# Graph layer of a two-layer model: order of the language rows, halves of the kernel row, and place of the next element's transposes

**Profile.** One profiled execution on the slowest core, in us unless ns is written; L12 is line 12 of the kernel. 1 busy time (PEld: TensorE's weight loads), 2 busy tenths in 40 slices (PEclk: granted clock), 3 DMA queues, 4 the chain that ended last, 5 costly groups with the idle time before them and its releaser, 6 DMA issues. The chain is left out here.

```text
span 6912.3 us, 360569 instructions
## 1 busy us (share of the span) xinstructions
PE 6344.5 (92%) x146088; PEld 5127.8 (74%) x146088; DVE 4918.2 (71%) x26672; ACT 2881.1 (42%) x11293; POOL 229.9 (3%) x1035
## 2 busy tenths in 40 slices
PE   5999999999999999999999999999997899999999
PEld 4888888888888888888888888888886455555555
DVE  6777777777777777777777777777776565666666
ACT  1444444444444444444444444444443233333333
POOL 0000000000000000000000000000000000000000
PEclk6555555555555555555555555555555999999999
DMA  1000000000000000000000000000001011101111
GB/s 62 4 22 4 22 4 22 4 22 4 22 10 15 22 4 22 4 22 4 22 4 22 4 22 4 22 4 22 22 4 73 19 35 34 37 26 38 38 38 34
DMA packets 64512, 140.40 MB, mean 20 GB/s; under 512 B 7360, under 2 KB 7360, under 8 KB 63168
## 3 DMA queue, kind: packets, MB, share of 16 engines
q1 hardware_dynamic: 63168, 119.57, 5.5%
HBM read 85.99 MB, written 33.55 MB: 17 GB/s over the span
## 5 line engine op out<-in xcount | busy, mean ns | idle before, releaser
L560 PEld LDWEIGHTS psum<-mem,w1m_hi 128*128 128x128 f16 x32768 | 1864.0, 104 | 511.7 <-ACT mem L357 443.5
L560 PE MATMUL psum<-mem,w1m_hi 128*128 128x24 bf16 x32768 | 1973.1, 181 | 260.9 <-DVE mem L397 207.6
L560 PEld LDWEIGHTS psum<-hid,w2t_hi 128*128 128x128 f16 x32768 | 1907.0, 104 | 377.4 <-DVE hid L500 362.3
L560 PE MATMUL psum<-hid,w2t_hi 128*128 128x24 bf16 x32768 | 2040.6, 183 | 92.1 <-DVE hid L500 17.3
L560 PE MATMUL psum<-hid,w2t_lo 128*128 128x24 bf16 x32768 | 2022.2, 181 | 12.3 <-issue 11.8
L560 PE MATMUL psum<-mem,w1m_lo 128*128 128x24 bf16 x32768 | 1976.0, 181 | 4.3
L560 PEld LDWEIGHTS psum<-hid,w2t_lo 128*128 128x128 f16 x32768 | 1931.9, 105 | 0.0
L560 PEld LDWEIGHTS psum<-mem,w1m_lo 128*128 128x128 f16 x32768 | 1851.8, 104 | 10.5 <-issue 10.5
L337 ACT ACTIVATE hid<-pre_sum 128x16 f32<-128x16 f32 x4096 | 866.1, 216 | 1117.3 <-DVE pre_sum L493 1109.5
L493 DVE TENSOR_REDUCE pre_sum<-psum 128x16 f32<-128x64 f32 x4096 | 874.1, 222 | 411.3 <-PE psum L560 399.4
L500 DVE TENSOR_TENSOR hid<-hid 128x16 f32<-128x16 f32 x8192 | 994.1, 169 | 136.9
(11 more groups left out here) (210 smaller groups left out, 6907.7 us busy)
## 6 DMA issues: line engine op xcount, KB each, us to landing
xa<-in_x SPq DMA_DIRECT2D x72, 256.0 KB, 4.7
rows_l<-x SPq DMA_DIRECT2D x9, 2048.0 KB, 8.8
xc<-in_x SPq DMA_DIRECT2D x64, 256.0 KB, 4.3
x<-xo SPq DMA_DIRECT2D x64, 256.0 KB, 3.3
xr<-x SPq DMA_DIRECT2D x64, 256.0 KB, 2.7
out<-o SPq DMA_DIRECT2D x64, 256.0 KB, 2.0
adj_sb<-in_adj SPq DMA_DIRECT2D x1, 4096.0 KB, 13.3
adj_m<-in_adj SPq DMA_DIRECT2D x1, 4096.0 KB, 21.3
```

The lines of the kernel that those rows point to most:

```text
L560: last = nc.tensor.matmul(banks[m // per][:, at:at + W], w[i][:, k, m * P:(m + 1) * P], parts[:, k, :, :], start=first and m % per == 0 an ...
```

**Starting point.**

| what | value |
|---|---|
| time, median of 3 runs | 6917.92 us (6917.44 to 6919.32) |
| the profiled execution: its own time, its span | 6914.1 us, 6912.3 us |
| TensorE (PE) busy | 6344.5 us, 92% of the span |
| VectorE (DVE) busy | 4918.2 us, 71% |
| ScalarE (ACT) busy | 2881.1 us, 42% |
| stretch 6230 to 6420, about one element: PE, DVE, ACT busy | 181.34, 119.16, 62.99 of 190 us |
| granted clock in that stretch | 0.99 |
| granted clock 6296 to 6299, 6299 to 6302, 6302 to 6305 | 0.75, 0.69, 1.00 |

**Task.**

```python
# B, T, D = 8, 1024, 512
def _L1_gnn_ref(h, causal_mask, W_lang, W_grav, W_V, W_O, gate_logit, log_sigma):
    def row_stochastic(A, mask):
        A = A * mask
        return A / jnp.maximum(A.sum(axis=-1, keepdims=True), EPS)
    z_l = jnp.einsum('bnd,ed->bne', h, W_lang)
    z_g = jnp.einsum('bnd,ed->bne', h, W_grav)
    v = jnp.einsum('bnd,ed->bne', h, W_V)
    zn = z_l / jnp.maximum(jnp.linalg.norm(z_l, axis=-1, keepdims=True), EPS)
    A_l = jnp.maximum(jnp.einsum('bnd,bmd->bnm', zn, zn), 0.0) * not_eye
    sq = jnp.sum(z_g * z_g, axis=-1, keepdims=True)
    d2 = jnp.maximum(sq + jnp.swapaxes(sq, -1, -2) - 2.0 * jnp.einsum('bnd,bmd->bnm', z_g, z_g), 0.0)
    A_g = jnp.exp(-d2 / (2.0 * sigma * sigma)) * not_eye
    K = w_l * row_stochastic(A_l, causal_mask) + (1.0 - w_l) * row_stochastic(A_g, causal_mask)
    out = jnp.einsum('bnm,bmd->bnd', K, v)
    return jnp.einsum('bnd,ed->bne', out, W_O)

h = jnp.maximum(_layernorm(x), 0.0)
x = x + _L0_gnn_ref(h, adj, ...)      # a recurrence over the 1024 tokens
h = jnp.maximum(_layernorm(x), 0.0)
x = x + _L1_gnn_ref(h, adj, ...)      # the graph layer, adj is the mask
```

**Patch.** The language row has two buffers, `A_l[0]` and `A_l[1]`, and two sums. VectorE does `lang(i + 1)` ahead of `grav_adj(i)` and `kernel_rows(i)`, not behind them. `apply(i)` waits for the first half of KT, multiplies it, and then waits for the second half. Of the next element's eight groups of transposes, two run between transpose(6) and apply(6), two ahead of transpose(7), and four behind transpose(7), where before four ran ahead of transpose(7) and four behind it; ScalarE takes the first two groups ahead of its part of block 7.

```diff
--- before.py
+++ after.py
@@ -662,7 +662,8 @@
             wT = [[sb(tmp, f"wT_{w}_{n}", [P, KD, D], F16) for n in ("hi", "lo")] for w in ("lang", "grav", "vo")]
             KT = [sb(tmp, f"KT_{n}", [P, T], F16) for n in ("hi", "lo")]
             half_sq = sb(tmp, "half_sq", [P, T])
-            A = [sb(tmp, f"A_{n}", [P, T]) for n in "lg"]
+            A_l = [sb(tmp, f"A_l_{n}", [P, T]) for n in range(2)]
+            A_g = sb(tmp, "A_g", [P, T])
             K = sb(tmp, "K", [P, T])
             xr = sb(tmp, "xr", [P, 2, D])
             o = sb(tmp, "o", [P, 2, D])
@@ -673,7 +674,7 @@
             adj_m = sb(tmp, "adj_m", [P, NT, T])
             above_l = sb(tmp, "above_l", [P, (NT - 1) * NT // 2 * P])
             coef = sb(tmp, "coef", [P, 4])
-            SUM_L, SUM_G, SUM_BELOW = coef[:, 0:1], coef[:, 1:2], coef[:, 2:3]
+            SUM_L, SUM_G, SUM_BELOW = (coef[:, 0:1], coef[:, 3:4]), coef[:, 1:2], coef[:, 2:3]
             biggest = sb(tmp, "biggest", [P, 2])
             out_scale = sb(tmp, "out_scale", [P, 2])
             gate = sb(tmp, "gate", [P, 8])
@@ -836,14 +837,18 @@
                     for i in range(NT):
                         if i:
                             transposed(i - 1)
+                        if i == NT - 1:
+                            hT_first(b + 1, 0)
+                            hT_first(b + 1, 1)
                         act.wait_ge(g_added, b * NT + i + 1)
                         nc.scalar.activation(gauss_row(i), gauss_row(i), ACT.Exp, scale=EXP_SCALE).then_inc(exp_done, 1)
                         act.wait_ge(coef_l, b * NT + i + 1)
-                        nc.scalar.activation(A[0][:, :], A[0][:, :], ACT.Copy, scale=SUM_L).then_inc(l_scaled, 1)
+                        nc.scalar.activation(A_l[i % 2][:, :], A_l[i % 2][:, :], ACT.Copy,
+                                             scale=SUM_L[i % 2]).then_inc(l_scaled, 1)
                         if i + 1 < NT - 1:
                             keep_above(i + 1)
-                    for i in range(4):
-                        hT_first(b + 1, i)
+                    hT_first(b + 1, 2)
+                    hT_first(b + 1, 3)
                     transposed(NT - 1)
                     for i in range(4, 8):
                         hT_first(b + 1, i)
@@ -1002,15 +1007,16 @@
                     def lang(i):
 
                         dve.wait_ge(sim_l, b * NT + i + 1)
-                        nc.vector.scalar_tensor_tensor(A[0][:, :], two_banks[0], 0.0, adj_m[:, i, :], ALU.max, ALU.mult,
-                                                       accum_out=SUM_L).then_inc(l_used, 1)
+                        nc.vector.scalar_tensor_tensor(A_l[i % 2][:, :], two_banks[0], 0.0, adj_m[:, i, :], ALU.max,
+                                                       ALU.mult, accum_out=SUM_L[i % 2]).then_inc(l_used, 1)
 
                     def lang_coef(i):
 
                         dve.wait_ge(l_used, b * NT + (i + 1 + START))
-                        link(nc.vector.tensor_scalar(SUM_L, SUM_L, DEG_GUARD[:, 0:1], None, ALU.max))
-                        link(nc.vector.reciprocal(SUM_L, SUM_L))
-                        nc.vector.tensor_tensor(SUM_L, SUM_L, WL, ALU.mult).then_inc(coef_l, 1)
+                        total = SUM_L[i % 2]
+                        link(nc.vector.tensor_scalar(total, total, DEG_GUARD[:, 0:1], None, ALU.max))
+                        link(nc.vector.reciprocal(total, total))
+                        nc.vector.tensor_tensor(total, total, WL, ALU.mult).then_inc(coef_l, 1)
 
                     def grav_add(i):
 
@@ -1018,14 +1024,14 @@
                         nc.vector.scalar_tensor_tensor(gauss_row(i), two_banks[1][:, i * P:], ss[:, 1, i:i + 1],
                                                        half_sq[:, i * P:], ALU.add, ALU.add).then_inc(g_added, 1)
                         if i:
-                            nc.vector.scalar_tensor_tensor(A[1][:, 0:i * P], two_banks[1][:, 0:i * P], 1.0,
+                            nc.vector.scalar_tensor_tensor(A_g[:, 0:i * P], two_banks[1][:, 0:i * P], 1.0,
                                                            adj_m[:, i, 0:i * P], ALU.min, ALU.mult,
                                                            accum_out=SUM_BELOW).then_inc(g_used, 1)
 
                     def grav_adj(i):
 
                         dve.wait_ge(exp_done, b * NT + i + 1)
-                        link(nc.vector.scalar_tensor_tensor(A[1][:, i * P:], gauss_row(i), 1.0, adj_m[:, i, i * P:],
+                        link(nc.vector.scalar_tensor_tensor(A_g[:, i * P:], gauss_row(i), 1.0, adj_m[:, i, i * P:],
                                                             ALU.min, ALU.mult, accum_out=SUM_G))
                         if i:
                             dve.wait_ge(g_used, b * (NT - 1) + i)
@@ -1038,7 +1044,7 @@
 
                         dve.wait_ge(KT_done, b * (2 * NT) + (2 * i + START))
                         dve.wait_ge(l_scaled, b * NT + i + 1)
-                        link(nc.vector.scalar_tensor_tensor(K[:, :], A[1][:, :], SUM_G, A[0][:, :],
+                        link(nc.vector.scalar_tensor_tensor(K[:, :], A_g[:, :], SUM_G, A_l[i % 2][:, :],
                                                             ALU.mult, ALU.add))
 
                         link(nc.vector.tensor_reduce(biggest[:, 0:1], K[:, :], AX.X, ALU.max,
@@ -1075,12 +1081,12 @@
                         lang_coef(i)
                         if i:
                             transposed(i - 1)
+                        if i + 1 < NT:
+                            lang(i + 1)
                         grav_adj(i)
                         kernel_rows(i)
-                        if i + 1 < NT:
-                            lang(i + 1)
-                            if i:
-                                out_rows(i - 1)
+                        if i and i + 1 < NT:
+                            out_rows(i - 1)
                         if i < 2:
                             for j in range(4 * i, 4 * i + 4):
                                 row_stats(b + 1, j)
@@ -1100,11 +1106,12 @@
 
             @block.tensor
             def _(pe):
-                def mm(dst, pairs):
+                def mm(dst, pairs, opens=True, closes=True):
 
                     todo = [(l[i], r[j]) for l, r in pairs for i, j in PART_PAIRS]
                     for n, (l, r) in enumerate(todo):
-                        last = nc.tensor.matmul(dst, l, r, start=n == 0, stop=n == len(todo) - 1)
+                        last = nc.tensor.matmul(dst, l, r, start=opens and n == 0,
+                                                stop=closes and n == len(todo) - 1)
                     return last
 
                 def parts(t, *index):
@@ -1128,9 +1135,10 @@
                                                 start=k == 0, stop=k == KD - 1)
                     last.then_inc(gw_ps, 1)
                 pe.wait_ge(gw_done, 16)
-                def hT_rows(n, first):
+                def hT_rows(n, blocks):
+                    first = blocks[0] // 4 * 4
                     pe.wait_ge(ln_done, n * NT + first + 4)
-                    for i in range(first, first + 4):
+                    for i in blocks:
                         if first:
                             pe.wait_ge(hT_done, n * 8 + i - 3)
                         for j in range(4):
@@ -1138,8 +1146,8 @@
                                                        rows_l[:, first + j, (i % 4) * P:(i % 4 + 1) * P], ident[:, :])
                         last.then_inc(hT_ps, 1)
 
-                hT_rows(0, 0)
-                hT_rows(0, 4)
+                hT_rows(0, range(0, 4))
+                hT_rows(0, range(4, 8))
                 with pe.Fori(0, B) as b:
                     for n in range(2 * NT):
                         if n < 4:
@@ -1220,11 +1228,13 @@
                             last.then_inc(KT_ps, 1)
 
                     def apply(i):
-                        pe.wait_ge(KT_done, b * (2 * NT) + (2 * i + 2 + START))
                         if i >= 2:
                             pe.wait_ge(o_done, b * NT + (i - 1 + START))
-                        mm(bank[6 + i % 2], [(parts(KT, every, slice(j * P, (j + 1) * P)), parts(v, every, j))
-                                             for j in range(NT)]).then_inc(o_ps, 1)
+                        for q in range(2):
+                            pe.wait_ge(KT_done, b * (2 * NT) + (2 * i + 1 + q + START))
+                            last = mm(bank[6 + i % 2], [(parts(KT, every, slice(j * P, (j + 1) * P)), parts(v, every, j))
+                                                        for j in range(4 * q, 4 * q + 4)], q == 0, q == 1)
+                        last.then_inc(o_ps, 1)
 
                     pe.wait_ge(v_done, b * NT + 6)
                     sims(1, 0)
@@ -1237,15 +1247,17 @@
                         if i == 0:
                             sims(0, 1)
                         if i == NT - 1:
```

(12 more changed lines are left out.)

**Predicted.** The prediction took TensorE to bound the graph layer, with VectorE setting the pace of its KT_lo waits. Per element 5.7 + 0.4 + 1.7 - 1.9 = 5.9 us, times 8 is 47 us slower: 6965 us, range 6938 to 6984.

**Outcome.** Change in run time: +0.76%.

The changed kernel takes 6965.02 us (6960.83 to 6970.66, 6 runs), the kernel before 6916.72 us (6908.61 to 6919.32, 6 runs). The ratio is 1.0076, 95% interval 1.0066 to 1.0086: the medians lie 48.3 us apart, 6.0 us for each of the eight elements. The ratio stands for slightly more than the medians: 1.0076 of 6916.72 us is 53 us, 6.6 us an element.

What follows compares the result with a forecast made beforehand.

Steps and rivals of the forecast that it cites:

- The stand: TensorE between sims(0,1) and transpose(0) waits 7 us for K(0); less the vanished 1.30 us above_l wait, 5.7 us net.
- The lower clock behind the stand: After TensorE's 7 us wait before transpose(0), the clock falls and matmuls take 0.63 instead of 0.38 us: 1.7 us more.
- Little is caught up: After block 0: lang(2) and lang(3) wait 0.4 us more; halves and earlier transposes give back 1.9 us over blocks 4 to 7.
- The sum: Whole graph layer: 5.7 + 0.4 + 1.7 - 1.9 = 5.9 us an element, times 8 is 47 us slower.
- The other side: Later VectorE rows have slack, halves recover half of the 6.9 us KT_lo waits, stall absorbed: 6890 us; faster 0.04.

**Why the prediction was right, and which of its terms were off.**

**The main cause.** VectorE executes in the order of its program. The change put lang(1), which reads TensorE's similarities sims(0,1), ahead of grav_adj(0) and kernel_rows(0), which make the row block K(0) and whose data were there. lang(1) had to wait for sims(0,1), and VectorE stood 7.42 us at it. K(0) came 7 us later, and TensorE, which has nothing between sims(0,1) and the transposes of K(0), waited 6.87 us in each of the eight elements. With lang(1) alone put back behind kernel_rows(0) the kernel took 6893.89 us, against 6965.02 us as changed (each beside its own runs of before, 0.9962 and 1.0076), that wait was gone, and an element took 184.8 and not 194.6 us. With the new order alone, without the halves and the moved transposes, it took 6977.35 us, ratio 1.0085.

**The stand, right.** The prediction had 7 us of waiting less the 1.30 us wait for above_l (kept similarities that ScalarE copies) that it covers, 5.7 us net. In the changed kernel the transposes of K(0) start 49.30 us into the element (counted from its copy of half_sq), where they started at 42.27, 7.0 us later. For the net the halves have to be in both kernels, as they save some 0.4 us at block 0 themselves: with the gap in TensorE filled, so that the clock stays up, the first product with K(0), apply(0), starts 54.36 us into the element, and with lang(1) put back 48.73 us. That is 5.6 us, 0.1 us less than forecast, and elements without any slow clock differ by as much at their end (190.2 against 184.6 us).

**The lower clock behind the stand, right in kind and too small.** Behind some waits of 2.2 us the clock falls for eight matmuls of 512 columns, which makes an element 1.6 to 1.7 us longer, called a slow stretch here. The prediction took the same 1.7 us for the stand of 7 us. It was 2.7 us. With the stand filled by 30 matmuls whose product nobody reads, the transposes of K(0) started at the same point of the element, the granted clock stayed at 1.00 and not at 0.50, apply(0) began 5.05 us behind them and not 7.79, and the kernel took 6945.09 us (ratio 1.0036). Behind the stand the clock is at half from the first instruction and stays there for some 5.6 us, until 6285.7 in the fifth element; behind a wait of 2.2 us it falls, if it does, near the end of the wait or up to 1.3 us later. The size isn't fixed by the length of the stand: with the new order alone, and the same stand of 6.87 us, the clock came back sooner and the cost was 1.9 us in the mean. The Trainium skill, "TensorE: Matmul & The Clock Gate", section "HAM oscillation — how this bites in real kernels", says that waits between bursts of matmuls throttle the engine again and that the next burst starts slow. The trace agrees: 0.50 granted behind the stand, with transposes of 1.97 us where they take 1.04 us.

**Little is caught up, right, though both of its terms were too small.** The prediction added 0.4 us for lang(2) and lang(3), which wait for similarities that aren't finished, and took off 1.9 us that halves and moved transposes give back in blocks 4 to 7. The new order in blocks 1 to 6 costs 0.8 us (184.6 us an element with only lang(1) put back, 183.8 with the old order everywhere, both without a slow stretch); there lang(3) stands 0.71 us, and lang(2) stands only where the clock is low. Halves and moved transposes give 2.6 us (186.35 before, 183.8 with both and the old order), and not only in blocks 4 to 7: 0.4 us of it is at block 0. Together that is 1.8 us given back, where the forecast had 1.5. In the fifth element apply(0) starts 8.0 us late and the next element 6.7 us late; on the way TensorE waits 1.21 us for KT_lo at block 2, where it had waited 0.52 us.

**The sum.** Forecast: 5.9 us an element, 47 us, 6965 us. Measured: 48.3 us by the medians, 6.0 us an element, and 6.6 us by the ratio and by the mean length of an element in one trace of each kernel. The runs give 5.6 (stand) + 0.8 (order in blocks 1 to 6) + 2.7 (clock) - 2.6 (halves and moved transposes) = 6.5 us; slow stretches of 1.7 us occur seven times in seven elements both before and in the changed kernel and drop out. That the forecast total is so near is partly luck: the clock term was 1.0 us and the order in the later blocks 0.4 us too small, and the gain was 0.7 us too small on the other side. And the number of slow stretches, which the prediction didn't ask for, was one to six in the other runs instead of seven, 1.7 us of the program's time for each.

**The other side, refuted.** The case against was that the later blocks have slack enough to absorb the stand and the halves recover half of 6.9 us. The halves do work: alone they gave 20 us (6892.62 us, ratio 0.9969), the moved transposes alone 19 us (6893.49 us, ratio 0.9973), both together 29 us (6890.65 us, ratio 0.9958). But beside the new order next to nothing is left of it in the trace (194.6 against 194.9 us an element): of some 2.5 us, by estimate, 1.4 went into a slow stretch at block 3 of every element and 0.8 into a longer low clock behind the stand. And the stand wasn't absorbed: elements without slow clock are 5.6 us longer with it than without.

**What stays open.** Why the same wait of 2.2 us at block 3 is followed by a slow stretch in one element and not in the next is not settled, nor why the clock came back sooner behind the stand with the new order alone; no run isolated it. The Trainium skill, on the same page, section "What's actually happening", says that the window over which the chip judges activity runs freely, so that the same kernel meets it at different phases. That equal waits of 2.20 us in neighbouring elements ended once at a clock of 0.58 and once at 1.00 fits this, but isn't a proof. It needn't look random: in the changed kernel the clock fell 99.0 to 99.3 us into every one of the eight elements.

**What to carry to other kernels.**

When an operation is moved ahead of others on an in-order engine, ask for each iteration apart, and for the first above all, whether its input is there by then: in blocks 1 to 6 the early language row cost 0.8 us of an undisturbed element (184.6 against 183.8), in block 0 it cost 5.6 us without the clock (190.2 against 184.6) and 9.8 us with it (194.6 against 184.8). A part that waits should be placed behind everything that is ready and that another engine waits for. Judge the parts of a change one by one: here two of three parts gave 20 and 19 us, and the third hid them.

**What the runs showed of the hardware.**

A short wait of TensorE can cost more than itself. Behind some waits of 2.2 us (31 of 77) eight matmuls of 512 columns took 0.63 instead of 0.38 us, 1.6 to 1.7 us more for the element, in none, one or two places of it. Behind a stand of 6.9 us the clock was at half in every element, and it cost 2.7 us in the changed kernel and 1.4 to 2.4 us with the new order alone, by the same 5.05 us at full clock. So a gain of 1.2 us of waiting and work, by eight transposes put into a wait, became 2.1 us an element, because there were three slow stretches in seven elements and not seven. Thirty matmuls whose product nobody reads fitted into a gap of 7 us, left the start of the transposes behind it where it was (49.3 us into the element), and returned the 2.7 us.
